# A conv block with a spectral branch: per-frequency mixing with phased weights, a DMA reordering of its result, and fillers between column steps

**Trace summary.** One profiled execution on the slowest core, in us unless ns is written; L12 is line 12 of the kernel. 1 busy time (PEld: TensorE's weight loads), 2 busy tenths in 40 slices (PEclk: granted clock), 3 DMA queues, 4 the chain that ended last, 5 costly groups with the idle time before them and its releaser, 6 DMA issues.

```text
span 2560.9 us, 65376 instructions
## 1 busy us (share of the span) xinstructions
PE 2395.4 (94%) x27748; PEld 1942.5 (76%) x27748; DVE 1812.0 (71%) x3219; ACT 1263.3 (49%) x2194; POOL 720.1 (28%) x984
## 2 busy tenths in 40 slices
PE   1799999999999999999999999999999999999997
PEld 1498695977859688695978869688695977869686
DVE  2377676877768677686877768677686777768755
ACT  1256354554636456354654636456353554636344
POOL 3615123151320415123141420415122151330410
PEclk8799999999999999999999999999999999999989
DMA  9504517063360724518063360714517063360403
GB/s 258 181 19 134 132 53 213 8 174 85 96 170 14 208 45 117 149 47 219 14 183 70 106 159 18 215 35 125 141 56 209 6 179 81 95 171 14 120 1 67
DMA packets 221702, 280.77 MB, mean 110 GB/s; under 512 B 15589, under 2 KB 212709, under 8 KB 212965
## 3 DMA queue, kind: packets, MB, share of 16 engines
q1 hardware_dynamic: 219680, 275.05, 40.0%
q10 hardware_dynamic: 1732, 1.54, 0.2%
HBM read 209.42 MB, written 67.11 MB: 108 GB/s over the span
## 4 chain that ended last, share of the span: by engine, by line
PE 75%; DVE 16%; issue 3%; ACT 2%; SPq 2%; POOL 0%; DMA 0%; DVEq 0%; POOLq 0%; ACTq 0%
PE pw L1069 15%; PE pw L1048 13%; PE ps L971 9%; PE ps L1121 7%; DVE u L636 6%; PE ps L1027 6%; DVE s_x L622 6%; PE ps L977 5%; PE ps L1094 4%; PE ps L987 3%; PE pw L890 3%; PE pw L955 2%; PE pw L911 2%; PE pw L927 2%; DVE s_x L603 1%
## 5 line engine op out<-in xcount | busy, mean ns | idle before, releaser
L421 POOL TENSOR_TENSOR pairs<-s_x 128x504 f32<-128x504 f32 (+1 forms) x272 | 278.6, 1024 | 1025.8 <-DMA s_x<-in_x_dram 814.0
L1048 PE MATMUL pw<-fwd,xp 100*128 100x100 f32 x4096 | 548.1, 279 | 13.4 <-issue 7.0
L622 DVE COPY s_x<-pw 64x400 f32<-64x400 f32 x768 | 440.2, 573 | 131.8 <-PE pw L1048 122.6
L1048 PEld LDWEIGHTS pw<-fwd,xp 100*128 100x128 f32 x4096 | 513.8, 197 | 22.7 <-DVE s_x L622 10.1
L771 ACT COPY xp<-ps 100x512 f32<-100x512 f32 x512 | 298.1, 586 | 293.1 <-PE ps L1027 291.7
L1069 PE MATMUL pw<-wf,s_x 128*128 128x128 f32 x3200 | 394.9, 279 | 1.6
L1069 PEld LDWEIGHTS pw<-wf,s_x 128*128 128x128 f32 x3200 | 371.1, 192 | 4.9 <-issue 4.1
L806 ACT COPY u<-pw 128x512 f32<-128x512 f32 (+1 forms) x416 | 235.5, 570 | 255.6 <-PE pw L1069 255.6
L636 DVE TENSOR_TENSOR u<-ps,u 100x512 f16<-100x512 f32 x512 | 313.3, 683 | 47.4 <-ACT u L817 44.5
L1027 PE MATMUL ps<-ident,s_x 128*100 128x128 f32 x2048 | 322.8, 285 | 16.1 <-DVE s_x L603 15.6
L502 DVE BATCH_NORM_STATS2 st<-xr 128x6 f32<-128x512 f32 x512 | 318.1, 682 | 22.5 <-DMA xr<-in_x_dram 18.1
(11 more groups left out here) (83 smaller groups left out, 2347.9 us busy)
## 6 DMA issues: line engine op xcount, KB each, us to landing
xr<-in_x_dram SPq DMA_DIRECT2D x64, 1024.0 KB, 15.9
out_dram<-xr SPq DMA_DIRECT2D x64, 1024.0 KB, 10.0
s_x<-in_x_dram SPq DMA_DIRECT2D x496, 128.0 KB, 3.0
xp<-in_x_dram SPq DMA_DIRECT2D x128, 256.0 KB, 5.3
u<-in_x_dram SPq DMA_DIRECT2D x128, 256.0 KB, 5.1
wf<-in_p_w_dram SPq DMA_DIRECT2D x1, 3200.0 KB, 12.6
xr<-in_q_w_dram SPq DMA_DIRECT2D x1, 3200.0 KB, 19.6
s_x<-in_x_dram SPq DMA_DIRECT2D x16, 96.0 KB, 2.5
```

Source lines behind the costliest of these rows:

```text
L421: pool.tensor_tensor(two[:, :, 1:W - 1], dst[:, :, 0:W - 2], dst[:, :, 2:W], ALU.add).then_inc(pool_step, 1)
L622: ins = dve.tensor_copy(dst, src[:, v])
L1048: ins = pe.matmul(pw[(m // 2) % 2][:, m % 2, PX * j:PX * j + PX], px[m % 2][0:PX, P * j:P * j + P], fwd[0:PX, :], start=True, stop=True)
```

**Old kernel.**

| | before |
|---|---|
| time, median of 3 (lowest to highest) | 2562.92 us (2558.23 to 2567.65) |
| profiled execution: its time / span | 2562.65 us / 2560.9 us |
| PE busy | 2395.4 us (94%) |
| VectorE (DVE) busy | 1812.0 us (71%) |
| ScalarE (ACT) busy | 1263.3 us (49%) |
| GpSimd (POOL) busy | 720.1 us (28%) |
| mean granted TensorE clock | 0.969 |
| chain that ended last | PE 75%, DVE 16%, issue 3%, ACT 2%, SPq 2% |

**Computes.**

```python
def _L0_conv_ref(x, conv_w, conv_b, bias):          # TRUNC = 16, K = 3
    w2d = broadcast(conv_w[..., None], (O, C, K, K))
    conv_out = conv3x3(x, w2d, pad=1) + conv_b
    x_fft = fftn(x, axes=(2, 3))[..., :16, :16]
    k_fft = fftn(zero_pad(w2d, H, W), axes=(2, 3))[..., :16, :16]
    out_fft = einsum('bcxy,kcxy->bkxy', x_fft, k_fft)   # a channel mix for each frequency
    return ifftn(out_fft, s=(H, W)).real + conv_out + bias

x = x + _L0_conv_ref(group_norm(x), conv_w, conv_b, bias)
x = x + _L1_conv_ref(group_norm(x), weight_re, weight_im)
# L1: a 3x3 conv by 10x10 tiles: transform each tile (PX = 100 points), mix channels at each
# frequency, transform back, keep 8x8 of each tile
```

**Modification.**

- The column spectrum is first turned into complex form by eight matmuls with plus or minus identity (`combine`), scaled by ScalarE, and then mixed by 16 matmuls of 64 columns, one for each row frequency, with weights `wk` that hold the taps' phases already. GpSimd makes `wk` once at the start. `brow` enters by one small matmul.
- The result is copied from PSUM half by VectorE, half by ScalarE, and four DMAs from SBUF to SBUF bring it into the layout that the inverse row transform reads.
- For the first image the last four chunks of the row transform's layout are loaded behind 4 of the 17 chunks of row pairs, and the row pairs come in another order.
- In `convolve` the next image's row transform starts one step earlier, and its last part precedes the last waves. In the tail, one filler stands behind each of the 16 column steps, and 10 more around the means; before there were 6 and 3.

```diff
+FIRST_ORDER = [0] + [c for n in range(1, GCHUNKS // 2) for c in (n, n + GCHUNKS // 2 - 1)] + [GCHUNKS - 2, GCHUNKS - 1]
...
-        MIXED_AFTER = [3, 6, 9, 12]
+        COMBINED_AFTER, MIXED_AFTER = 3, 9
+        Z_DMAS = 4
...
+        def mixed(cg):
+            src = wide[3][2 * TRUNC * cg:2 * TRUNC * cg + 2 * TRUNC, 0:4 * C]
+            return z_raw[:, cg:TRUNC:4, :], src.rearrange("p (f o) -> p f o", o=C)
+
+        def by_column_rank(eng, it, u):
+            eng.wait_ge(z_out, upto(it, u, 1, 1))
+            eng.wait_ge(z_out_act, upto(it, u, 1, 1))
+            row = 20 * W
+            for kg in range(Z_DMAS):
+                src = bass.AP(tensor=xp[:, :].tensor, offset=kg * row, ap=[[4 * row, 8], [C, TRUNC], [1, C]])
+                dst = bass.AP(tensor=xp[:, :].tensor, offset=12 * W + C * kg, ap=[[row, P], [1, C]])
+                eng.dma_start(dst, src).then_inc(z_done, 16)
...
@@ rows_of_channels (SyncE)
                     if n == 0 and (it or u):
-                        sp.wait_ge(z_full, upto(it, u, 1))
+                        sp.wait_ge(z_done, upto(it, u, 16 * Z_DMAS))
@@ row_pairs (SyncE), behind its loads
+                if not first:
+                    by_column_rank(sp, it, u)
@@ the first image's loads (SyncE)
             rows_of_channels(0, 0, range(0, XH_BUFS))
-            row_pairs(0, 0, True)
+            row_pairs(0, 0, True, range(4))
             rows_of_channels(0, 0, range(XH_BUFS, XH_CHUNKS))
+            row_pairs(0, 0, True, range(4, GCHUNKS))
@@ GpSimd, ahead of the first box sums
+            pool.tensor_tensor(wk[:, :, :], w_of[0], at[0], ALU.mult).then_inc(wk_step, 1)
+            for a in range(1, K0):
+                ...
+                pool.tensor_tensor(wk_part, w_of[a], at[a], ALU.mult).then_inc(wk_step, 1)
+                pool.wait_ge(wk_step, 2 * a)
+                pool.tensor_tensor(wk[:, :, :], wk[:, :, :], wk_part, ALU.add).then_inc(wk_step, 1)
@@ VectorE
                 dve.wait_ge(z_full, upto(it, u, 1, 1))
-                link(dve.tensor_copy(z_t, wide[3][:, 0:4 * C]))
-                dve.tensor_tensor(z_t[0:1, 0:C], z_t[0:1, 0:C], brow[:, :], ALU.add).then_inc(z_done, 1)
+                for cg in range(2):
+                    ins = dve.tensor_copy(*mixed(cg))
+                ins.then_inc(z_out, 1)
@@ ScalarE; spectrum_normalised now in the first transpose stage, behind its fill 3
-                act.activation(u_t, u_t, ACT.Copy, scale=sm[0][:, 6:7]).then_inc(uu_done, 1)
+                act.activation(x_t, wide[0].rearrange("p (k m) -> p k m", m=2 * TRUNC), ACT.Copy,
+                               scale=sm[0][:, 6:7]).then_inc(uu_done, 1)
...
-            def mixed(it, u, q):
-                act.wait_ge(y_full, upto(it, u, 4, q + 1))
-                act.copy(y_t[:, q, :], wide[q][:, 0:2 * K0 * C]).then_inc(y_done, 1)
+            def summed(it, u):
+                act.wait_ge(z_full, upto(it, u, 1, 1))
+                for cg in range(2, 4):
+                    ins = act.copy(*mixed(cg))
+                ins.then_inc(z_out_act, 1)
@@ TensorE
-            def mix(it, u, groups):          # 4 matmuls of 384 columns
-            def sum_taps(it, u):             # 6 matmuls of 256 columns
+            def combine(it, u):
+                pe.wait_ge(uu_out, upto(it, u, 1, 1))
+                out = wide[0].rearrange("p (k m r n) -> p r k m n", m=4, r=2, n=4)
+                for r in range(2):
+                    for part in range(2):
+                        for h in range(2):
+                            lower = h ^ r ^ part
+                            sign = minus if (part and lower) or (h and not r and (part ^ lower)) else ident
+                            ins = pe.matmul(out[C * h:C * h + C, r], sign[:, C * lower:C * lower + C],
+                                            u_t[:, :, part, :].rearrange("p k (m n) -> p k m n", n=4),
+                                            start=(part == 0), stop=(part == 1))
+                ins.then_inc(x_full, 1)
+
+            def mix(it, u):
+                pe.wait_ge(uu_done, upto(it, u, 2, 2))
+                for k in range(TRUNC):
+                    f, cg = k // 4, k % 4
+                    dst = wide[3][2 * TRUNC * cg:2 * TRUNC * cg + 2 * TRUNC, C * f:C * f + C]
+                    ins = pe.matmul(dst, x_t[:, k, :], wk[:, k, :], start=True, stop=(k > 0))
+                    if k == 0:
+                        pe.matmul(dst, ident[0:1, 0:2 * TRUNC], brow[0:1, :], start=False, stop=True)
+                ins.then_inc(z_full, 1)
...
-                pe.wait_ge(z_done, upto(it, u, 1, 1))                       # rows_inverse
+                pe.wait_ge(z_done, upto(it, u, 16 * Z_DMAS, 16 * Z_DMAS))
...
-                pe.wait_ge(box_dve, upto(it, u, DVE_BOXES, DVE_BOXES))      # convolve
-                after = {1: 0, 3: 1, 5: 2, 7: 3}
+                after = {0: 0, 2: 1, 4: 2, 6: 3}                            # and waits by chunk in taps_of
...
-                waves_of(0)
-                for j in range(1, CONV_STEPS):
+                for j in range(CONV_STEPS):
                     if j >= 2:
                         ...
+                    if more and j == CONV_STEPS - 1:
+                        rows_dft_transposed(it, u + 1, range(3, 4))
                     waves_of(j)
...
-                if more:
-                    rows_dft_transposed(it, u + 1, range(3, 4))
-                    keep_busy(6, wide[1])
+            def columns_between(it, u, part, more):
+                for k in part:
+                    if more:
+                        columns_dft(it, u + 1, range(k, k + 1))
+                    keep_busy(1, wide[1])
...
@@ products, n == 3 of the second group
-                        pe.wait_ge(z_done, upto(it, u + 1, 1, 1))
+                        pe.wait_ge(z_out, upto(it, u + 1, 1, 1))
+                        pe.wait_ge(z_out_act, upto(it, u + 1, 1, 1))
...
@@ image (TensorE)
-                if more:
-                    columns_dft(it, u + 1, range(0, 2))
+                columns_between(it, u, range(0, TRUNC // 2), more)
+                keep_busy(2, wide[1])
                 pe.wait_ge(conv_done, upto(it, u, CONV_FILLS, CONV_FILLS))
                 mean(it, u, 1, 0)
-                if more:
-                    columns_dft(it, u + 1, range(2, 6))
+                keep_busy(4, wide[1])
                 mean(it, u, 1, 1)
-                if more:
-                    columns_dft(it, u + 1, range(6, TRUNC))
-                keep_busy(3, wide[1])
+                columns_between(it, u, range(TRUNC // 2, TRUNC), more)
+                keep_busy(4, wide[1])
```

More of the change, by code:

```diff
@@ L116, in constants @@
     e = np.exp(-1j * th * pos[:, None] * kk[None, :])
[L117 to L129, removed]
+    dft = np.stack([e.real, e.imag], -1).reshape(H, 2 * TRUNC).astype(f32)
+    out["dft2"] = np.concatenate(2 * [dft.reshape(C, 4 * TRUNC)], 0)
+    by_rank = e.reshape(H, 4, 4).transpose(0, 2, 1).reshape(H, TRUNC)
+    out["dft"] = np.concatenate([by_rank.real, by_rank.imag], 1).astype(f32)
+    out["minus"] = -np.eye(P, dtype=f32)
+    phase = np.exp(-1j * th * np.arange(K0)[:, None] * kk[None, :])
+    out["phase"] = np.stack([np.repeat(phase.real[None, :, :], C, 0),
+                             np.repeat(phase.imag[None, (1, 2, 0), :], C, 0)]).reshape(P, K0 * TRUNC).astype(f32)
     g = np.zeros((4, 2, 4, TRUNC, 2, H))
@@ L135, in constants @@
         g[q, 1, q, :, 0], g[q, 1, q, :, 1] = ph.imag, ph.real
+    g = g.reshape(8, 4, TRUNC, 2, H).transpose(0, 1, 3, 2, 4)
     out["rows"] = g.reshape(8, P, H).transpose(1, 0, 2).reshape(P, 8 * H).astype(f32)
@@ L193, in conv_preact_kernel @@
         ft = u3[:, 0:4096].bitcast(f16).rearrange("p (h o) -> p h o", o=C)
-        u_t = xp[:, 16 * W:20 * W].rearrange("p (q kx n) -> p q kx n", q=4, n=8)
-        y_t = xp[:, 0:12 * W].rearrange("p (q n) -> p q n", q=4)
+        u_t = xp[:, 16 * W:20 * W].rearrange("p (k r m) -> p k r m", r=2, m=TRUNC)
+        x_t = px[0].rearrange("p (k m) -> p k m", m=2 * TRUNC)
+        z_raw = xp[0:2 * TRUNC, 0:8 * W].rearrange("p (k o) -> p k o", o=C)
         z_t = px[1][:, 0:4 * C]
@@ L201, in conv_preact_kernel @@
         dft2 = sb("dft2", [P, 4 * TRUNC])
-        dft, taps, rows = sb("dft", [P, 2 * TRUNC]), sb("taps", [P, 2 * K0, P]), sb("rows", [P, 8, H])
+        dft, rows = sb("dft", [P, 2 * TRUNC]), sb("rows", [P, 8, H])
+        minus, phase = sb("minus", [P, P]), sb("phase", [P, K0, TRUNC])
+        wk = sb("wk", [P, TRUNC, C])
+        wk_part = u3[:, 0:TRUNC * C].rearrange("p (k o) -> p k o", o=C)
         cols = sb("cols", [P, W], f16)
-        w, ws, wm = sb("w", [P, 3 * C]), sb("ws", [P, 3 * C]), sb("wm", [P, 2 * K0 * C])
+        w, ws = sb("w", [P, 3 * C]), sb("ws", [P, 3 * C])
         brow, b1 = sb("brow", [1, C]), sb("b1", [1, 1])
@@ L217, in conv_preact_kernel @@
         const_late = sem("const_late")
+        phase_in = sem("phase_in")
```

(100 more changed lines are left out.)

16 lines of the change are left out of this document (6 added, 10 removed).

**Effect.** The kernel now needs 2.2% more time.

The changed kernel took 2612.83 us (median of 4, 2611.21 to 2619.3) against 2560.57 us before: a ratio of 1.0219, 95% interval 1.0177 to 1.0261. It is slower by 52 us, where 31 us less was forecast, and lies outside the range given. One execution of the run with the reordering DMAs earlier on SyncE took 6298.11 us; its time and ratio are those of its other three.

What follows compares the result with a forecast made beforehand. TensorE was taken to bound nearly every stage, except the first image's loads, the transpose stage and the convolution's tail. The terms 17 + 37 - 53 + 30 gave 31 us saved: 2532 us, range 2500 to 2562.

Steps and rivals of the forecast that it cites:

- first image: Loads of the first image: thirteen chunks of row pairs load behind the last row-transform chunk; 17 us saved, once, against four DMAs.
- transpose stage: Transpose stage, 15 times: new products fit between transposes, so the second products start about 2.5 us earlier; 37 us saved.
- convolution and tail: Tail, 15 times: 17 more fillers cost about 4 us of TensorE time, tiles start about 3.5 us later; 53 us lost.
- clock: Behind the tail: if fillers hold the clock up, up to 2.8 us back; counted 1.7 us an image, 25 us.
- last image: Last image, whose tail was nearly empty: fillers holding the clock up give back 5 us.
- the DMAs have the second products and transposes to land in: Transpose stage: the DMAs can land during the second products and transposes; no cost given for this in the sum.
- The way to a loss that the forecast did name: Fillers delay the tail, the clock falls all the same, the earlier row transform waits for loads: about 2580 us; slower 0.08.

**Why the prediction was wrong.**

The forecast was 2532 us, 31 us less than before, from five terms (first image, transpose stage, convolution and tail, clock, last image); the kernel took 2613 us, 52 us more.

**The main cause was missing from the sum.** Late DMA traffic made TensorE stop in the last inverse of an image. The four DMAs that reorder the mixed result stand on SyncE's queue between the loads of row pairs and the next image's loads and store. They take 2.67 us to issue and 1.28 us to land, so 3 MB of traffic ended 9.0 to 10.5 us behind the second transpose stage and not 5.4 to 7.5 us (images 1 to 14). In that stretch TensorE runs through short matmuls and transposes (96 in 2.97 us), and by the trace the packets that bring its program (16,384 bytes, one for 251 of its records) came late: the one that each stop waited for started only in the last 2.9 us of the bulk traffic. TensorE stopped for 2 to 5 us in each of the images 1 to 15: idle time that nothing released, in pauses over 0.6 us, went from 14.2 to 56.6 us, and behind a stop of 3.38 us the mean clock of 7 us was 0.76. Together that is 3.54 us in the last inverse and about 0.6 us in the convolution behind it, in the mean of an image. Two runs show from both sides that late traffic is the cause. With the same DMAs on ScalarE's queue the ratio to the kernel before fell from 1.0219 (1.0177 to 1.0261) to 1.0041 (1.0016 to 1.0066), some 46 us, and the unreleased idle time to 28.9 us. The kernel before, its next loads held back by some 3.5 us and nothing else changed, went to 1.0146 (1.0104 to 1.0187). Issuing the DMAs earlier on SyncE's own queue, amid the row pairs, helped little (1.0147, 1.0082 to 1.0212), since the queue never made up the 2.66 us of issuing. That it is the program's packets that TensorE waits for, and not some other thing that late traffic holds up, is shown by where it stops: in the traces of all eight kernels, 112 pauses over 0.6 us that nothing releases, each stands exactly 193 records past a multiple of 256 records of TensorE, and 256 records go to a packet. Why such a packet comes late beside bulk traffic is not shown.

**The step that failed in the prediction** is the sentence that the DMAs have the second products and transposes to land in. It asked only when their result is needed, and there was time enough for that: in the later images nothing waited for it on TensorE. It didn't ask what stands behind them on their queue. The new wait ahead of the next loads stood in the diff, and its cost was left out of the sum. What the runs showed in its place is the stops above, some 65 us by the sum below. The way to a loss that the forecast did name went otherwise: it feared that the clock would fall despite the fillers and that the earlier row transform would wait for its loads, but the clock behind the tail rose, and that wait stood in the first image alone (3.24 us).

**First image, 17 us expected from the new order of its loads: right.** The convolution started at 83.8 us and not at 99.5, 15.7 us earlier: the wait for the last chunk of the row transform fell from 20.75 to 3.24 us, while TensorE waited 12.26 us for the reordering DMAs where it had waited 7.53 us for VectorE.

**Transpose stage, 2.5 us an image expected from the new mixing: right.** It went from 13.65 to 11.49 us, 2.16 us, times 15 is 32 us (37 expected).

**Convolution and tail, 3.5 us an image lost: right in size, in part by luck.** An image without stops took 35.24 + 10.50 = 45.74 us, before 32.77 + 9.19 = 41.96 us, 3.8 us more. The forecast put nearly all of it down to the 17 new fillers, about 4 us of TensorE time. With 9 fillers and the new order, convolution and tail took 44.95 us (changed kernel 46.47, before 42.24, all with their stops), so the fillers cost some 1.5 us and the order some 2.7. The old order and fillers alone brought the changed kernel's ratio from 1.0219 to 1.0074 (1.0043 to 1.0104), 37 us. This is the second cause of the loss, and the forecast knew its size.

**Clock, 1.7 us an image given back: too much, and for the wrong reason.** The first pixel group, the stage behind the tail, gained 0.79 us an image, 12 us in 15. The fillers did hold the clock up: over the 24 us from its start it was 0.80 to 1.00 before, and 1.00 in 13 of the images 1 to 15 after. But with the old number of fillers in the new order the clock was 0.91 to 0.97 and the group no slower (24.66 us and 24.93), and with the old order and the old fillers it took 25.21 us where the kernel before took 25.72. So no run here shows that the fillers gave this back, and some 0.5 us of it came without them, perhaps only from one profile to another (the kernel before with late loads took 25.19 us). The last image gained 5.0 us (143.5 to 138.6), as expected; its first pixel group went from 28.6 to 23.7 us, and took 27.2 us with 3 fillers in the changed kernel, 25.8 us with 9 and 23.7 with the new 26, so there the fillers do give some 3.5 us.

The terms as measured, 15.7 + 32 - 57 + 12 + 5, come to about 8 us saved; the missing term, which must then be some 65 us of stops and of the low clock behind them (15 times the 3.54 and 0.6 us above are 62), makes the loss of 57 us in the profiled span. With the DMAs on ScalarE's queue and the convolution and tail as before, the rest of the change takes 2519 us, a ratio of 0.9825 (0.9765 to 0.9886) to the kernel before.

**What to carry to other kernels.**

A new DMA has two prices: when its result is needed, and what it pushes back on the queue that issues it. Look at the queue's own timeline for what stands behind it, and in which stage that traffic will now run. Where TensorE's time shows waits that end with "issue" in the middle of equal instructions, count its records from one to the next (here always a multiple of 256) and look for bulk traffic that ends at the same moment; here the stops fell in rows of short matmuls and transposes, and rows of longer ones were not tried. Ask of fillers not only whether they hold the clock up but whether the stage behind gets shorter by it: here they raised it, and the stage was no shorter. And work moved out of a tail is missed there if TensorE then has to wait for another engine.

**What the runs showed of the hardware that I had not expected.**

- TensorE stopped for 2 to 5 us in unrolled code with no semaphore to wait for, and went on 2.19 to 2.48 us past the start of a 16,384-byte packet of the instruction queue; that packet started in the last 2.9 us of 3 MB of loads and store, which ran at 296 GB/s.
- All 112 such pauses over 0.6 us in eight traces hold up a record of TensorE that is number 193 past a multiple of 256.
- A stop of 3.38 us inside a busy stretch was followed by a granted clock of 0.50 over 3 us (0.76 over 7 us).
- 26 fillers an image in place of 9 kept the clock at 1.00 in 13 of 15 images (0.91 to 0.97 with 9), and the stage behind was no shorter (24.93 us and 24.66).
- Four DMAs from SBUF to SBUF, in rows of 256 bytes, cost the queue that issues them 2.67 us; in the first image, beside 6.4 MB of weights on their way, TensorE waited 12.26 us until they had landed.
